# Conditioning stage: token sums of four batches through a selector weight, diagonal picked inside the Gram-Schmidt loop, mixing products ahead of the gate

### Which function is being tuned?

```python
def gram_schmidt(X):
    for i in range(r):
        q = Q[:, i] / (norm(Q[:, i]) + EPS)
        Q = Q.at[:, i].set(q)
        Q = Q.at[:, i + 1:].add(-outer(q, q @ Q[:, i + 1:]))
# conditioning (L0): hidden_states (4, 1024, 512), U and V (512, 32)
basis = gram_schmidt(U) @ gram_schmidt(V).T
pooled = hidden_states.mean(axis=1)
h1 = relu(pooled @ gate_w1.T + gate_b1)
strength = sigmoid(h1 @ gate_w2.T + gate_b2) * sigmoid(safety_score)
feats = (hidden_states @ basis) @ basis.T[:, :R]
x = hidden_states + strength * (feats @ resp_w.T + resp_b + safety_bias)
# L1: adaLN from sin/cos of the timestep (emb @ W_ada + b_ada), q/k/v projections,
# attention with bias and mask over 16 heads, output projection, feed-forward
```

### Which lines change?

- Token sums: batch b uses as weight four columns, of which column b is ones and the rest zeros, so that all four batches add into one bank of their own (four partitions). The sums no longer wait for the adaLN row or for ScalarE; one copy empties them after the Gram-Schmidt loop, and four transposes turn them.
- Diagonal: in place of one 64x1024 product and one 64x1024 reduction after the loop, each step picks the entry of the row before it with a reduction over 32 elements, between the shuffle and the wait for the norm.
- Mixing products stand ahead of the gate's in TensorE's program; the gate's hidden layer stands after the first of them.
- ScalarE takes over the fourfold copy of the response weight (from GpSimd, step 2), the copy of the transposed U and V (from VectorE, step 5), and the final strength product and bias row (from GpSimd). The sigmoid of the safety score comes ahead of the hidden layer.
- The argument reduction of sin and cos runs on both halves at once where it can: 10 operations for 14.
- The load of x of batch 3 is issued ahead of a load of a projection weight.

```diff
--- before.py
+++ after.py
@@ -127,7 +127,7 @@
         uv = k.sb("uv", [P, KC, 2 * R])
         uvt = k.sb("uvt", [2 * R, D])
         rows = k.sb("rows", [2 * R, R, 2 * R])
-        picked = k.sb("picked", [2 * R, R, R])
+        picked = k.sb("picked", [2 * R, R])
         norm = k.sb("norm", [2 * R, R])
         normeps = k.sb("normeps", [2 * R, R])
         inv = k.sb("inv", [2 * R, R])
@@ -147,7 +147,8 @@
         wada = k.sb("wada", [P, KC, 2 * D])
         bada = k.sb("bada", [1, 2 * D])
         xin = k.sb("xin", [P, 2, NQT, D])
-        sums = k.sb("sums", [1, B, D])
+        sums = k.sb("sums", [B, D])
+        select = k.sb("select", [P, B, B])
         pooled = k.sb("pooled", [P, KC * B])
         hid = k.sb("hid", [P, B])
         gw2 = k.sb("gw2", [P, 1])
@@ -173,12 +174,13 @@
         p_w1 = k.ps("p_w1", [P, 512])
         p_rw = k.ps("p_rw", [P, 512])
         p_small = k.ps("p_small", [P, 512])
+        p_sum = k.ps("p_sum", [P, 512])
 
         uv_in, rw_in, tok_in, freq_in, ada_in, bada_in = (k.sem(n) for n in ("uv_in", "rw_in", "tok_in", "freq_in", "ada_in", "bada_in"))
         w1_in, gate_in, rb_in = (k.sem(n) for n in ("w1_in", "gate_in", "rb_in"))
         x_in, wraw_in = k.sems("x_in", 2), k.sems("wraw_in", 2)
         ident_set, eye_set, ones_set, rw4_set = (k.sem(n) for n in ("ident_set", "eye_set", "ones_set", "rw4_set"))
-        uvt_ps, uvt_set, gram_ps, row_set, norm_set = (k.sem(n) for n in ("uvt_ps", "uvt_set", "gram_ps", "row_set", "norm_set"))
+        uvt_ps, uvt_set, gram_ps, row_set, norm_set, picked_set = (k.sem(n) for n in ("uvt_ps", "uvt_set", "gram_ps", "row_set", "norm_set", "picked_set"))
         arg_set, emb_set, ada_ps, ada_out = (k.sem(n) for n in ("arg_set", "emb_set", "ada_ps", "ada_out"))
         w1t_ps, w1t_set, rw_ps, rw_hi, sum_ps, sum_set = (k.sem(n) for n in ("w1t_ps", "w1t_set", "rw_ps", "rw_hi", "sum_ps", "sum_set"))
         pooled_ps, pooled_set, hid_ps, hid_set, gate_ps, gate_set = (k.sem(n) for n in ("pooled_ps", "pooled_set", "hid_ps", "hid_set", "gate_ps", "gate_set"))
@@ -194,7 +196,7 @@
         state = p_st[0:2 * R, 2 * R:4 * R]
         p_mixed, p_core = p_st[0:R, 4 * R:6 * R], p_st[0:R, 6 * R:7 * R]
         p_gmix, p_vtv, p_core4 = p_w1[R:2 * R, 0:R], p_w1[0:R, R:2 * R], p_w1[0:R, 2 * R:3 * R]
-        SUM_AT = (17, 22, 27)
+        eye_col = p_st[0:2 * R, 8 * R:9 * R]
 
         @block.sync
         def _(sp):
@@ -219,8 +221,8 @@
             load_w(2)
             load_w(3)
             load_x(2)
+            load_x(3)
             load_w(4)
-            load_x(3)
             load_w(5)
             sp.wait_ge(ada_out, 2)
             sp.wait_ge(done, 1)
@@ -240,16 +242,15 @@
                                    fill=1.0, base=0, pattern=[[-1, R]], channel_multiplier=1).then_inc(eye_set, 1)
                 pool.wait_ge(eye_set, q + 1)
             link(pool.memset(ones[:, :], 1.0))
+            link(pool.memset(select[:, :, :], 0.0))
+            for b in range(B):
+                link(pool.memset(select[:, b, b:b + 1], 1.0))
             link(pool.memset(keep["neghalf"][:, :], -0.5))
             link(pool.memset(keep["eps"][:, :], LN_EPS))
             link(pool.memset(cond[:, 3 * D:CW], 0.0))
             pool.wait_ge(ident_set, 1)
             pool.tensor_copy(keep["identb"][:, :], ident[:, :]).then_inc(ones_set, 1)
             pool.wait_ge(ones_set, 1)
-            pool.wait_ge(rw_in, 16)
-            for q in range(4):
-                pool.tensor_copy(rw4[:, :, q * R:(q + 1) * R], rw[:, :, :]).then_inc(rw4_set, 1)
-                pool.wait_ge(rw4_set, q + 1)
             pool.wait_ge(rb_in, 32)
             pool.tensor_tensor(rbias[:, 0, :], rbias[:, 0, :], rbias[:, 1, :], ALU.add).then_inc(rb_set, 1)
             for n, (src, c0) in enumerate(splits):
@@ -264,30 +265,14 @@
                 link(pool.tensor_copy(high, raw))
                 pool.tensor_tensor(low, raw, high.bitcast(F32), ALU.subtract).then_inc(split_done, 1)
 
-            pool.wait_ge(gate_set, 2)
-            pool.tensor_tensor(cond[:, 3 * D:3 * D + 1], gate[:, 0:1], gate[:, 1:2], ALU.mult).then_inc(strength_set, 1)
-            pool.wait_ge(strength_set, 1)
-            pool.wait_ge(rb_set, 1)
-            pool.tensor_tensor(cond[:, 2 * D:3 * D], rbias[:, 0, :], cond[:, 3 * D:3 * D + 1].to_broadcast([B, D]), ALU.mult).then_inc(done, 1)
-
         @block.tensor
         def _(pe):
             def sum_x(b):
                 pe.wait_ge(x_in[b % 2], 16 * (b // 2 + 1))
-                if b < 2:
-                    pe.wait_ge(ada_out, 2)
-                else:
-                    pe.wait_ge(sum_set, b - 1)
                 for t in range(NQT):
-                    last = pe.matmul(p_row[b % 2][0:1, :], ones[:, 0:1], xin[:, b % 2, t, :], start=t == 0, stop=t == NQT - 1)
+                    last = pe.matmul(p_sum[0:B, :], select[:, b, :], xin[:, b % 2, t, :], start=b == 0 and t == 0,
+                                     stop=b == B - 1 and t == NQT - 1)
                 last.then_inc(sum_ps, 1)
-
-            def pool_x(b):
-                pe.wait_ge(sum_set, b + 1)
-                for c in range(KC):
-                    last = pe.matmul(p_small[:, c * B + b:c * B + b + 1], sums[0:1, b, c * P:(c + 1) * P], ones[0:1, 0:1],
-                                     start=True, stop=True)
-                last.then_inc(pooled_ps, 1)
 
             ident = keep["ident"][:, :]
             pe.wait_ge(ident_set, 1)
@@ -312,30 +297,27 @@
             for c in range(KC):
                 last = pe.transpose(p_w1[:, c * P:(c + 1) * P], w1[:, c * P:(c + 1) * P], ident)
             last.then_inc(w1t_ps, 1)
-            pe.wait_ge(rw4_set, 4)
+            pe.wait_ge(rw4_set, 1)
             for c in range(KC):
                 last = pe.transpose(p_rw[:, c * P:(c + 1) * P], rw4[:, c, :], ident)
             last.then_inc(rw_ps, 1)
 
-            sum_x(0)
-            for b in range(1, B):
+            for b in range(B):
                 sum_x(b)
-                pool_x(b - 1)
-            pool_x(B - 1)
+            pe.wait_ge(sum_set, 1)
+            for c in range(KC):
+                last = pe.transpose(p_small[:, c * B:(c + 1) * B], sums[:, c * P:(c + 1) * P], keep["ident"][0:B, 0:B])
+            last.then_inc(pooled_ps, 1)
+            pe.wait_ge(mixt_set, 1)
+            pe.wait_ge(uvt_set, 1)
+            pe.matmul(p_gmix, gram[R:2 * R, :], mixt[R:2 * R, :], start=True, stop=True).then_inc(gmix_ps, 1)
+            pe.matmul(p_mixed[:, 0:R], mixt[0:R, :], uvt[0:R, 0:R], start=True, stop=True)
+            pe.transpose(p_mixed[:, R:2 * R], mixt[0:R, :], keep["ident"][0:R, 0:R]).then_inc(mixed_ps, 1)
             pe.wait_ge(pooled_set, 1)
             pe.wait_ge(w1t_set, 1)
             for c in range(KC):
                 last = pe.matmul(p_small[:, 32:32 + B], w1t[:, c, :], pooled[:, c * B:(c + 1) * B], start=c == 0, stop=c == KC - 1)
             last.then_inc(hid_ps, 1)
-            pe.wait_ge(hid_set, 1)
-            pe.wait_ge(gate_in, 64)
-            pe.matmul(p_small[0:B, 64:65], hid[:, :], gw2[:, 0:1], start=True, stop=True).then_inc(gate_ps, 1)
-
-            pe.wait_ge(mixt_set, 1)
-            pe.wait_ge(uvt_set, 1)
-            pe.matmul(p_gmix, gram[R:2 * R, :], mixt[R:2 * R, :], start=True, stop=True).then_inc(gmix_ps, 1)
-            pe.matmul(p_mixed[:, 0:R], mixt[0:R, :], uvt[0:R, 0:R], start=True, stop=True)
-            pe.transpose(p_mixed[:, R:2 * R], mixt[0:R, :], keep["ident"][0:R, 0:R]).then_inc(mixed_ps, 1)
             pe.wait_ge(gmix_set, 1)
             pe.matmul(p_vtv, mixt[R:2 * R, :], gmix[R:2 * R, :], start=True, stop=True).then_inc(vtv_ps, 1)
             pe.wait_ge(mixed_set, 1)
@@ -343,6 +325,9 @@
             pe.matmul(p_core, vtv[:, :], mixed[:, 0:R], start=True, stop=True).then_inc(core_ps, 1)
             pe.wait_ge(core_set, 1)
             pe.matmul(p_core4, mixed[:, R:2 * R], core[:, :], start=True, stop=True).then_inc(core4_ps, 1)
+            pe.wait_ge(hid_set, 1)
+            pe.wait_ge(gate_in, 64)
+            pe.matmul(p_small[0:B, 64:65], hid[:, :], gw2[:, 0:1], start=True, stop=True).then_inc(gate_ps, 1)
             pe.wait_ge(core4_set, 1)
             for c in range(KC):
                 last = pe.matmul(p_uv[:, c * P:(c + 1) * P], uvt[0:R, c * P:(c + 1) * P], core4[:, :], start=True, stop=True)
@@ -366,13 +351,16 @@
             act.dma_start(gb2[:, :], io["L0_cond_gate_b2"].partition_broadcast(B)).then_inc(gate_in, 16)
             act.dma_start(safety[:, :], io["condB_safetyscore"].rearrange("(b o) -> b o", o=1)).then_inc(gate_in, 16)
 
-            def empty_sum(b):
-                act.wait_ge(sum_ps, b + 1)
-                act.activation(sums[0:1, b, :], p_row[b % 2][0:1, :], ACT.Copy).then_inc(sum_set, 1)
-
             for i in range(R):
                 act.wait_ge(row_set, i + 1)
                 act.activation(norm[:, i:i + 1], rows[:, i, i:i + 1], ACT.Sqrt, scale=-1.0).then_inc(norm_set, 1)
```

(72 more changed lines are left out.)

### What does the profiler show before the change?

The page is one execution under the profiler, slowest core; times in us unless marked ns, Lnnn a source line. Parts: engine busy times, 40 slices in busy tenths (PEclk is TensorE's granted clock), DMA queues, the critical chain, the costliest instruction groups (busy, mean ns, idle before and its releaser), DMA issues. The chain is left out here.

```text
span 2363.9 us, 45390 instructions
## 1 busy us (share of the span) xinstructions
PE 2251.6 (95%) x14661; PEld 1693.0 (72%) x14725; DVE 1612.3 (68%) x2869; ACT 1245.6 (53%) x2194; POOL 1175.0 (50%) x707
## 2 busy tenths in 40 slices
PE   7499999789999999999999999789999999999999
PEld 1377777557777777777777777567888888888887
DVE  6467667279999999999999999555444444444443
ACT  2134344378888989988888898432121212112121
POOL 4333333299998999899989998110101010010100
PEclk9799999899999999999999999999999999999999
DMA  6389989899999999999999999332211111111110
GB/s 240 104 289 329 324 298 330 321 406 349 347 351 373 347 347 342 378 343 349 338 368 368 341 343 328 91 117 72 67 63 49 49 40 58 39 59 62 40 36 18
DMA packets 242688, 538.37 MB, mean 228 GB/s; under 512 B 29741, under 2 KB 82989, under 8 KB 242618
## 3 DMA queue, kind: packets, MB, share of 16 engines
q1 hardware_dynamic: 231256, 519.83, 60.8%
q10 hardware_dynamic: 11362, 17.67, 2.2%
HBM read 419.94 MB, written 117.47 MB: 227 GB/s over the span
## 5 line engine op out<-in xcount | busy, mean ns | idle before, releaser
L1006 POOL TENSOR_TENSOR b_bias<-b_bias,b_mask 128x1024 f32<-128x1024 f32 x448 | 946.3, 2154 | 110.4 <-DMA b_mask<-mask_scratch 66.8
L1166 DVE CUSTOM_DVE_ANT_0 b_bias<-b_p_s,b_bias 128x1024 f32<-128x1024 f32 x512 | 619.9, 1211 | 30.1 <-POOL b_bias L1006 18.4
L1104 ACT ACTIVATE b_prob<-b_bias,b_negmax 128x1024 f32<-128x1024 f32 x512 | 588.6, 1150 | 91.6 <-DVE b_negmax L1166 81.4
L1043 PEld LDWEIGHTS b_p_t<-k_ident,b_prob 128*128 128x128 f32 x4096 | 474.6, 141 | 180.7 <-issue 106.1
L1043 PE MATMUL b_p_t<-k_ident,b_prob 128*128 128x128 f32 x4096 | 587.3, 276 | 1.7 <-ACT b_probt L1113 1.6
L1550 ACT ACTIVATE f_act_f<-f_p_h,f_b 128x512 f32<-128x512 f32 x128 | 88.0, 688 | 627.9 <-PE f_p_h L1460 625.0
L1175 DVE COPY b_probt<-b_p_t 128x512 f32<-128x512 f32 x512 | 352.5, 689 | 63.8 <-PE b_p_t L1043 63.0
L1024 PE MATMUL b_p_s<-b_key,b_q 128*128 128x512 f32 x1024 | 365.5, 438 | 21.3 <-DMA b_q<-q_scratch 14.5
L1385 POOL TENSOR_TENSOR f_ht_f<-f_y,f_b 128x512 f32<-128x512 f32 x32 | 41.1, 1284 | 683.1 <-DVE f_y L1578 639.3
L1113 ACT ACTIVATE b_probt<-b_p_t 128x512 f32<-128x512 f32 x512 | 297.4, 581 | 7.6 <-PE b_p_t L1043 7.6
L1057 PE MATMUL b_p_pair<-b_probt,b_val 128*32 128x256 f32 x4096 | 274.3, 386 | 1.1 <-DVE b_ctxn L1190 1.1
(11 more groups left out here) (207 smaller groups left out, 2731.3 us busy)
## 6 DMA issues: line engine op xcount, KB each, us to landing
b_bias<-in_fside_Bx16xSxS SPq DMA_DIRECT2D x512, 512.0 KB, 5.9
b_key<-k_scratch SPq DMA_DIRECT2D x64, 512.0 KB, 6.1
b_q<-q_scratch SPq DMA_DIRECT2D x64, 512.0 KB, 7.0
q_scratch<-a_out_hi SPq DMA_DIRECT2D x64, 256.0 KB, 2.4
q_scratch<-a_out_lo SPq DMA_DIRECT2D x64, 256.0 KB, 2.4
k_scratch<-a_out_hi SPq DMA_DIRECT2D x64, 256.0 KB, 3.8
k_scratch<-a_out_lo SPq DMA_DIRECT2D x64, 256.0 KB, 3.8
c_xin<-in_x SPq DMA_DIRECT2D x4, 2048.0 KB, 13.2
```

What stands on the lines that cost most here:

```text
L1006: pool.tensor_tensor(bias[:, buf, :], bias[:, buf, :], mask[:, r, :], ALU.add).then_inc(masked, 1)
L1043: last = pe.transpose(bank[:, c * P:(c + 1) * P], prob[:, j % NPROB, kc * P:(kc + 1) * P], keep["ident"][:, :])
L1104: act.activation(prob[:, j % NPROB, :], bias[:, j % NBIAS, :], ACT.Exp, bias=negmax[:, h % 2, col:col + 1], scale=-1.0, accum_out=total[:, ...
L1166: dve.tensor_tensor_reduce(bias[:, j % NBIAS, :], p_s[j % 2][:, :], bias[:, j % NBIAS, :], -1.0, NO_KEY, ALU.add, ALU.min, negmax[:, h % 2 ...
```

### How fast was the old version?

| what | us |
|---|---|
| time, median of 3 (range) | 2366.19 (2365.77 to 2368.32) |
| time of the profiled execution | 2365.71 |
| its span | 2363.9 |
| busy PE / DVE / ACT / POOL | 2251.6 / 1612.3 / 1245.6 / 1175.0 |
| first Gram-Schmidt shuffle starts | 8.80 |
| usual wait of DVE for the norm, each step | 0.27 |
| period of an undisturbed step | 1.49 |
| last product of the adaLN and weight transposes ends on PE | 23.74 |
| first token sum starts on PE | 31.01 |
| x of batch 2, of batch 3: issued, first product on it | 40.79, 49.05; 47.66, 57.12 |
| first mixing product starts on PE | 67.83 |
| store of the conditioning row issued | 70.76 |
| m4 written | 73.19 |
| first load of the next stage issued | 74.49 |

### Did it help?

New time over old: 0.9959, so close to no change.

The changed kernel takes 2357.01 us (median of 9 runs, 2354.16 to 2362.13) against 2366.23 us before in the same measurement (9 runs, 2365.59 to 2369.68). The ratio is 0.9959, interval 0.9950 to 0.9968: 0.4% or 9.2 us faster. The forecast was 5.8 us, with a range down to 2357.0 us.

What follows compares the result with a forecast made beforehand. The 32 dependent VectorE steps and short products behind them bound the first stage. Diagonal 4.8 us earlier (7.0 removed, 2.2 added), plus 3.1 idle, minus 2.1 given back: 5.8 us net, so 2360.4 us, range 2357.0 to 2365.0.

Steps and rivals of the forecast that it cites:

- What bounds the stage: First 74.5 us: 32 dependent VectorE steps and the short products behind them set the end; TensorE's sums only by delaying those.
- The later stages: Everything after the barrier that ends the first 74.5 us: claimed unchanged.
- the price of the small pick: One 32-element pick in each of 31 steps: 0.34 us against 0.27 us of waiting, 0.07 a step, 2.2 us added.
- The sine argument in 10 operations instead of 14: Chain up to the ready diagonal: four operations of the sine arguments removed at 0.2 each, 0.8 us saved.
- The diagonal's tail: Diagonal's product and reduction, 1.63 + 1.21 us, replaced by one pick of about 0.4: 2.4 us saved.
- ScalarE's two waits behind unfinished sums: In the dependent steps, ScalarE standing before unfinished token sums: 2.7 us at one, 0.4 at a later one, both removed.
- The moved copy: Copy of the transposed U and V, removed from the chain up to the ready diagonal: 0.7 us saved.
- VectorE's idle time before the first mixing product: VectorE idled 3.43 us for a product held behind token sums and gate; 3.1 us of it goes.
- What was given back behind it: Losses set against the savings: 0.5 us at the pooled transposes and 1.6 at hidden layer and gate, 2.1 together.
- Its 0.5 for the pooled transposes: After the loop, pooled transposes wait for ScalarE's copy: 0.5 us given back.
- Its 1.6 for the hidden layer and the gate: Hidden layer and gate placed inside the mixing chain: 1.6 us given back.
- The strongest rival: A small pick costing 0.6 us or more: 0.28 more in 31 steps, 8.7 us, hence 2369 us; chance of slower 0.06.

### Why the prediction had the direction and not the size

**Main cause.** The kernel became 9.2 us faster (2357.01 against 2366.23 us, ratio 0.9950 to 0.9968), and 9.04 us of it lie in the conditioning stage, whose successor's first load is issued at 65.45 instead of 74.49 us. The largest part comes from the token sums, which no longer wait for the adaLN row or for ScalarE. The kernel before with that alone changed reached this point 6.05 us earlier (68.44 us; whole kernel 2361.20 us beside 2367.69 us of the kernel before), and the changed kernel with that alone put back reached it 4.94 us later (70.39 us; whole kernel 2363.89 us in the same measurement). The sums act twice: in the Gram-Schmidt loop ScalarE no longer stands before an unfinished sum (3.1 us of waits), and at the loop's end TensorE is free for the mixing products instead of busy with the last sum (2.4 us of VectorE's idle time with the sums alone changed, 3.1 us with the whole change). Another 0.4 us of the 6.05 is the 64x1024 diagonal product, which took 1.22 instead of 1.63 us.

**What bounds the stage.** The prediction said that the 32 dependent steps and the short products behind them set the end, and the sums matter where they hold those up. That held for the path to m4, the matrix that the next stage needs: c_mixt, the mixed matrix behind the 32 steps, came 7.75 us earlier and the rest of the stage shrank by 1.29 us, together the 9.04. What the prediction did not see is the stage's second end, the store of the row of conditioning values, which hangs on the gate. Before, m4 alone set the end; after the change the two paths end within about 0.05 us of each other (next load 1.31 us behind m4, 3.32 us behind the store's issue; the least seen in any run is 1.30 and 3.28). With the diagonal put back the store alone set it. So in the changed kernel a shorter mixing chain alone would gain next to nothing. The later stages stayed as they were, as forecast (span less the stage 2289.4 and 2289.3 us).

**The step that failed: the price of the small pick.** The prediction added an instruction of 0.18 us, an accumulator read of 0.08 and two issue gaps to 0.34 us, compared that with the 0.27 us in which VectorE waits for the norm, and charged 0.07 us in each of 31 steps, 2.2 us. The lengths were right (0.17 and 0.07 us), the sum was not: instructions overlapped where none had to wait for the other. The pick started 0.08 us before the shuffle ended, the accumulator read 0.10 us behind the pick. With the diagonal picked after the loop again, the last reciprocal started at 56.40 instead of 56.41 us, so the 31 picks cost 0.01 us at most; with each pick doubled, 31 more cost 0.2 us. Of the predicted 0.34 us a pick, all but the last 0.09 us lay beside the shuffle, and that fitted into the 0.27 us of waiting. This one term is two thirds of the 3.2 us by which the forecast of 5.8 us fell short of the stage's 9.04.

The Trainium skill says, in "VectorE: DVE Perf Modes", section "Two Vector instructions with no wait between them", that a held instruction starts only when every earlier one has finished, held meaning in the main that its operands or output begin in another group of 32 partitions than those of the instructions before it in the same memory. Shuffle and pick start at the same partition, so by that rule the pick is not held, and the trace agrees (24.58 us against the shuffle's end at 24.66).

**Terms that were too small.** The sine argument in 10 operations instead of 14 was put at 0.8 us and gave 1.16: four operations less at 0.2, and the remaining pairs without a wait overlap (two operations in 0.25 us where one took 0.17). The diagonal's tail was put at 2.4 us and measured 3.12 - 0.44 = 2.68 in the two traces. But 0.4 us of this belongs to the sums, since the 64x1024 product took 1.22 us in both kernels that have it and start the sums early; with the diagonal alone put back c_mixt came 2.27 us later, and the next stage started 2.48 us later, as the store was then the last to end. The 0.2 us of a single wait of a state update that is gone stood in no term.

**Terms that were right or nearly so.** ScalarE's two waits behind unfinished sums, 2.71 + 0.42 us, are gone (forecast 3.1). The moved copy gave 0.60 us (forecast 0.7). VectorE's idle time before the first mixing product fell by 3.09 us (3.43 to 0.34), forecast 3.1. What was given back behind it, from the gmix copy to the next stage's first load, grew from 6.31 to 8.11 us, 1.8 us; the forecast had 2.1 in all, but in other parts. Its 0.5 for the pooled transposes did not come: the first mixing product started 0.06 us behind c_mixt (57.06 against 57.00). Its 1.6 for the hidden layer and the gate came as 1.43, the growth of VectorE's wait ahead of the vtv copy from 0.16 to 1.59 us. Another 0.35 is a longer wait ahead of the m4 copy (1.14 instead of 0.79 us) behind products of the same recorded length (2.07 us); it shows in some traces and not in others, and its cause stays open. The order of TensorE's program is worth less than the idle time it removes: with the gate's products put back ahead of the mixing ones VectorE idled 3.28 us, but the stage was only 1.50 us longer.

**What the prediction did not have.** The clock works in both directions. Sums directly behind the transposes run at full clock (granted 1.00, 2.4 GHz) where they began at half (0.50) after 7.27 us of idling: 13.90 us for two batches instead of 16.62. Sums that end early leave TensorE idle for 2.4 us before the pooled transposes, and the clock falls to half during the hidden layer: its products took 1.68 us, but 1.05 us in the kernel before and in the kernel with the sums put back, where TensorE was busy until then. The mixing products themselves took the same time before and after (0.31, 0.28 and 0.31 us), as they ran at half clock in both. The Trainium skill says, in "TensorE: Matmul & The Clock Gate", section "Part 1: The HAM clock gate", that the default state is throttled and activity releases it. The traces agree: 0.50 in the first sums after 7.27 us of idling, 0.94 in the 13 us of sums behind them, 1.00 in the sums that follow the transposes directly.

The strongest rival, a pick of 0.6 us or more that would have made the kernel slower (2369 us), is excluded by the pick's 0.17 + 0.07 us. Its sum was slightly off: 0.6 less the 0.34 us already charged is 0.26 us a step, 8.1 us, not 0.28 and 8.7.

**What stays open.** ScalarE took over three pieces of GpSimd's work, and the store now waits for the gate behind the mixing chain. No run puts these back alone, so their share is known only as far as the steps above leave room for it.

### What carries over to other kernels?

Before pricing a small instruction in a dependent loop, subtract the time in which the engine waits anyway, and do not add up the lengths of instructions that have no wait between them: here a second pick started 0.10 us behind the first, though it is 0.17 us long. Work that stands ahead of the critical product in an in-order engine has to end before that product is ready, or it takes back what was saved elsewhere; so start it as soon as its data is there, with a bank of its own (here 6.05 us alone of 9.04). Where a stage ends on two paths, follow both: the one that had 0.4 us to spare before sets the end as soon as the other is shortened, as the store did. The prices of parts do not add: those of the sums, the pick and the order, each put back alone, are 4.94 + 2.48 + 1.50 = 8.9 us, with the 1.16 us of the sine arguments and the 0.60 us of the moved copy 10.7, against 9.04 measured.

### What did the runs show of the hardware?

- VectorE overlapped small instructions that did not wait for each other: shuffle, pick and accumulator read of 0.22, 0.17 and 0.07 us took 24.44 to 24.75, 0.31 us; two picks with their reads took 0.29 us (24.63 to 24.92).
- A 128x512 fp32 product with a weight of four columns took as long as with one, 592 ns by the recorded median, so summing four batches into four partitions of a bank cost nothing over one row each, and the copy of four rows by ScalarE took 0.57 us against 0.59 for one row.
- The 64x1024 diagonal product took 1.63 us before and 1.22 us in two experiments. Before, it started at 61.66 us while GpSimd was in a 2.34 us subtraction (59.87 to 62.21 us) and TensorE was summing; in the two experiments GpSimd was idle and TensorE was at most in small transposes. Which of them slowed it stays open; no run isolated it.
